# Selective scan of a Mamba block: one of four u*B products on GpSimd, relu of the step sizes on VectorE, the delta*x products on GpSimd

### What does this kernel compute?

```python
delta = jax.nn.softplus(dt @ dt_proj_w.T + dt_proj_b)
A = -jnp.exp(A_log)
dA = jnp.exp(jnp.einsum('bld,dn->bldn', delta, A))
dBx = (delta * xs)[..., None] * Bm[:, :, None, :]
def step(h, inp):
    dA_t, dBx_t, C_t = inp
    h = dA_t * h + dBx_t
    y = jnp.einsum('bdn,bn->bd', h, C_t)
    return (h, y)
h0 = jnp.zeros((b, D_INNER, D_STATE), x.dtype)
_, ys = lax.scan(step, h0, (dA.transpose(1, 0, 2, 3), dBx.transpose(1, 0, 2, 3), Cm.transpose(1, 0, 2)))
y = ys.transpose(1, 0, 2) + xs * D_skip
```

### What was edited?

For the last of the four blocks, `u * B` is made on GpSimd, between its two products with C; VectorE's product covers three blocks. For GpSimd, ScalarE copies B from `psB` to one of two buffers in SBUF (`Bs`), one step ahead; VectorE's product and TensorE's next spread wait for that copy too. The relu of the step sizes moves from ScalarE to VectorE (`add` the bias, `max` with 0, from PSUM), and `u = delta * xs` of the first three blocks from VectorE to GpSimd.

```diff
--- before.py
+++ after.py
@@ -328,6 +328,7 @@
         free = wparts[:, :, :, :, :].rearrange("p s w q n -> p (s w q n)").bitcast(F32)
         u = free[:, 0:DB * MN].rearrange("p (d n) -> p d n", d=DB)
         Cs = [free[:, DB * MN + i * MW:DB * MN + (i + 1) * MW] for i in range(4)]
+        Bs = [free[:, DB * MN + i * MW:DB * MN + (i + 1) * MW] for i in range(4, 6)]
 
         xnf = xn[:, :, :].rearrange("p t n -> p (t n)")
         zg = [xnf[:, 0:MN], xnf[:, MN:2 * MN], xT3[:, 0, 0:MN], xT3[:, 1, 0:MN]]
@@ -416,6 +417,9 @@
         m_delta = sem("m_delta")
         m_u = sem("m_u")
         m_b = sem("m_b")
+        m_bs = sem("m_bs")
+        m_dbp = sem("m_dbp")
+        m_abs = sem("m_abs")
         m_c = sem("m_c")
         m_cs = sem("m_cs")
         m_dA = sem("m_dA")
@@ -615,12 +619,29 @@
             for dst, key in ((mwin, "mwin"), (mwx, "mwx"), (mwdt, "mwdt"), (mwo, "mwo")):
                 pool.dma_start(dst, a[key]).then_inc(mw_in, DMA)
 
+            for d in range(DB - 1):
+                pool.wait_ge(m_delta, d + 1)
+                nc.gpsimd.tensor_tensor(u[:, d, :], delta[:, d, :], xs[:, d, :], ALU.mult).then_inc(m_u, 1)
+
+            def last_times_b(k):
+
+                c, n = divmod(k, DS)
+                pool.wait_ge(m_bs, k + 1)
+                if c and n == 2:
+                    pool.wait_ge(m_y, c)
+                nc.gpsimd.tensor_tensor(dBx[k % 2][:, DB - 1, :], u[:, DB - 1, c * MW:(c + 1) * MW], Bs[k % 2], ALU.mult)\
+                    .then_inc(m_dbp, 1)
+
+            pool.wait_ge(m_u, DB)
+            last_times_b(0)
             for k in range(NC * DS):
 
                 pool.wait_ge(m_cs, k + 1)
                 if k >= 2:
                     pool.wait_ge(m_acc, k - 1)
                 for h in range(2):
+                    if h and k + 1 < NC * DS:
+                        last_times_b(k + 1)
                     b = slice(2 * h, 2 * h + 2)
                     pool.wait_ge(m_h, DB * k + 2 * h + 2)
                     nc.gpsimd.tensor_tensor(hC[k % 2][:, b, :], hS[k % 2][:, b, :],
@@ -921,6 +942,7 @@
                 c, n = divmod(k, DS)
                 if k:
                     pe.wait_ge(m_db, k)
+                    pe.wait_ge(m_bs, k)
                 nc.tensor.matmul(psB[:, 0:MW], ident[0:48, DR + n:DR + n + 1].broadcast_to([48, P]),
                                  dbc[:, c * MW:(c + 1) * MW], start=True, stop=True).then_inc(m_b, 1)
                 if k:
@@ -1223,10 +1245,9 @@
                 for c in range(NC):
                     n = slice(c * MW, (c + 1) * MW)
                     act.wait_ge(h_done, i + 1)
-                    last = nc.scalar.activation(delta[:, d, n], psH[i % H_BANKS][:, 0:MW], ACT.Abs, bias=mdb[:, d:d + 1])
-                    nc.scalar.activation(u[:, d, n], psH[i % H_BANKS][:, 0:MW], ACT.Relu, bias=mdb[:, d:d + 1]).then_inc(h_used, 1)
+                    nc.scalar.activation(delta[:, d, n], psH[i % H_BANKS][:, 0:MW], ACT.Abs, bias=mdb[:, d:d + 1]).then_inc(m_abs, 1)
                     i += 1
-                own(last)
+                act.wait_ge(m_abs, (d + 1) * NC)
                 own(nc.scalar.activation(delta[:, d, :], delta[:, d, :], ACT.Exp, scale=-1.0))
                 for j in range(len(QUADS)):
                     m = len(QUADS) * d + j
@@ -1250,8 +1271,18 @@
                 act.wait_ge(m_h, DB * (k + 1))
                 nc.scalar.activation(carry[:, n * DB:(n + 1) * DB], hS[k % 2][:, :, MW - 1], ACT.Copy).then_inc(m_carry, 1)
 
+            def copy_b(k):
+
+                act.wait_ge(m_b, k + 1)
+                if k >= 2:
+                    act.wait_ge(m_dbp, k - 1)
+                nc.scalar.activation(Bs[k % 2], psB[:, 0:MW], ACT.Copy).then_inc(m_bs, 1)
+
+            copy_b(0)
             act.wait_ge(m_delta, DB)
             for k in range(NC * DS):
+                if k + 1 < NC * DS:
+                    copy_b(k + 1)
                 act.wait_ge(m_c, k + 1)
                 if k >= 4:
                     act.wait_ge(m_hc, 2 * (k - 3))
@@ -1792,6 +1823,10 @@
 
             for d in range(DB):
 
+                for c in range(NC):
+                    i = H0["mamba_dt"] + d * NC + c
+                    dve.wait_ge(m_abs, d * NC + c + 1)
+                    ts(u[:, d, c * MW:(c + 1) * MW], psH[i % H_BANKS][:, 0:MW], mdb[:, d:d + 1], 0.0, ALU.add, ALU.max).then_inc(h_used, 1)
                 for j, (_, c_) in enumerate(QUADS):
                     m = len(QUADS) * d + j
                     dve.wait_ge(sq_ready, m + 1)
@@ -1799,14 +1834,16 @@
                     dve.wait_ge(m_poly, m + 1)
                 tt(delta[:, d, :], prod, u[:, d, :], ALU.add).then_inc(m_delta, 1)
                 dve.wait_ge(m_delta, d + 1)
-                tt(u[:, d, :], delta[:, d, :], xs[:, d, :], ALU.mult).then_inc(m_u, 1)
+            tt(u[:, DB - 1, :], delta[:, DB - 1, :], xs[:, DB - 1, :], ALU.mult).then_inc(m_u, 1)
 
             def times_b(k):
+
+                dve.wait_ge(m_bs, k + 1)
                 c = k // DS
                 dve.wait_ge(m_b, k + 1)
                 if k == 0:
                     dve.wait_ge(m_u, DB)
-                tt(dBx[k % 2], u[:, :, c * MW:(c + 1) * MW], wide(psB[:, 0:MW], DB, MW), ALU.mult).then_inc(m_db, 1)
+                tt(dBx[k % 2][:, 0:DB - 1, :], u[:, 0:DB - 1, c * MW:(c + 1) * MW], wide(psB[:, 0:MW], DB - 1, MW), ALU.mult).then_inc(m_db, 1)
 
             def scan(k, d):
                 n, s = k % DS, DB * k + d
@@ -1840,6 +1877,7 @@
                 if k + 1 < NC * DS:
                     times_b(k + 1)
                 scan(k, 2)
+                dve.wait_ge(m_dbp, k + 1)
                 scan(k, 3)
             finish(NC - 1)
             first_weights_lo("f2", 0)
```

### Where does the old version spend its time?

The page is one execution under the profiler, slowest core; times in us unless marked ns, Lnnn a source line. Parts: engine busy times, 40 slices in busy tenths (PEclk is TensorE's granted clock), DMA queues, the critical chain, the costliest instruction groups (busy, mean ns, idle before and its releaser), DMA issues.

```text
span 1851.3 us, 22610 instructions
## 1 busy us (share of the span) xinstructions
PE 1449.7 (78%) x8406; PEld 1056.1 (57%) x8406; DVE 1315.3 (71%) x1881; ACT 795.6 (43%) x1356; POOL 617.5 (33%) x390
## 2 busy tenths in 40 slices
PE   2792777299798999759885878878797998389994
PEld 2572566285577888638531323333556777378883
DVE  7655667875636887576849999999655557478884
ACT  1001566106345777422366544445251112167771
POOL 8013355100103676400002666666200000237753
PEclk7695899698899999869885999999999999599997
DMA  5003456302104777511000000000130000357874
GB/s 213 1 23 105 149 190 221 111 7 71 60 27 158 244 254 245 186 44 37 1 0 0 0 1 0 1 1 0 44 145 18 1 0 24 110 187 249 257 235 141
DMA packets 72729, 174.05 MB, mean 94 GB/s; under 512 B 16898, under 2 KB 38524, under 8 KB 72108
## 3 DMA queue, kind: packets, MB, share of 16 engines
q1 hardware_dynamic: 60716, 132.24, 21.7%
q0 software_dynamic: 11904, 40.37, 6.4%
HBM read 152.71 MB, written 19.87 MB: 93 GB/s over the span
## 4 chain that ended last, share of the span: by engine, by line
PE 44%; DVE 32%; ACT 11%; issue 8%; DMA 3%; POOL 1%; ACTq 0%; SPq 0%; DVEq 0%; POOLq 0%
PE psY L811 12%; DVE work L1814 10%; PE psH L718 9%; PE psY L734 6%; PE psH L760 4%; PE psY L775 3%; ACT xn L1085 3%; PE psY L823 3%; DVE wparts L1362 3%; DVE work L1809 2%; ACT work L1068 2%; ACT wparts L1031 2%; DVE work L1482 1%; DMA xn<-zd_f 1%; DVE x L1519 1%
## 5 line engine op out<-in xcount | busy, mean ns | idle before, releaser
L718 PE MATMUL psH<-V,wparts 128*128 128x256 f16 x2160 | 259.7, 281 | 57.0 <-DVE wparts L1362 53.9
L626 POOL TENSOR_TENSOR work<-work,wparts 128x904 f32<-128x904 f32 x96 | 201.7, 2101 | 237.1 <-DVE work L1814 232.7
L718 PEld LDWEIGHTS psH<-V,wparts 128*128 128x128 f16 x2160 | 213.0, 100 | 98.7 <-DVE wparts L1362 61.5
L734 PE MATMUL psY<-wparts,work 128*128 128x256 f16 x2160 | 244.8, 273 | 2.9 <-DVE wparts L1362 2.9
L1482 DVE SCALAR_TENSOR_TENSOR work<-xn,work 128x512 f16<-128x512 f32 x180 | 140.8, 784 | 138.4 <-ACT work L1068 138.3
L734 PEld LDWEIGHTS psY<-wparts,work 128*128 128x128 f16 x2160 | 211.2, 98 | 28.6 <-DVE wparts L1362 3.7
L1085 ACT ACTIVATE xn<-psH,b 128x256 f32<-128x256 f32 x360 | 153.2, 488 | 157.3 <-PE psH L718 157.3
L944 PE MATMUL psH<-work,ident 128*128 128x452 f32 x384 | 175.5, 585 | 46.1 <-POOL work L626 31.9
L1814 DVE TENSOR_TENSOR_SCAN work<-psM,carry,work 128x452 f32<-128x452 f32 x192 | 206.6, 1134 | 0.4
L1244 ACT ACTIVATE psM<-adjT,mA 128x452 f32<-128x452 f32 x192 | 123.1, 642 | 153.6 <-DVE work L1814 153.6
L561 POOL DMA_INDIRECT V<-xd_f,gi x40 | 45.5, 1137 | 361.2 <-DVEq L1467 350.1
(11 more groups left out here) (276 smaller groups left out, 2413.7 us busy)
## 6 DMA issues: line engine op xcount, KB each, us to landing
stage<-in_w SPq DMA_DIRECT2D x102, 512.0 KB, 5.5
work<-in_w SPq DMA_DIRECT2D x36, 512.0 KB, 3.8
adjT<-in_w SPq DMA_DIRECT2D x36, 512.0 KB, 4.4
wparts<-in_w SPq DMA_DIRECT2D x18, 512.0 KB, 5.9
adjT<-in_adj SPq DMA_DIRECT2D x11, 677.0 KB, 17.2
adjT<-in_adj POOLq DMA_DIRECT2D x1, 7447.0 KB, 21.6
tmp<-in_b SPq DMA_DIRECT2D x30, 128.0 KB
b<-in_b SPq DMA_DIRECT2D x28, 128.0 KB
```

The source lines that it names most:

```text
L626: nc.gpsimd.tensor_tensor(hC[k % 2][:, b, :], hS[k % 2][:, b, :], Cs[k % 4].rearrange("p (o n) -> p o n", o=1).broadcast_to([P, 2, MW]), A ...
L718: last = nc.tensor.matmul(psH[i % H_BANKS][:, f % 2 * BLK:(f % 2 + 1) * BLK], wp[fb][:, s, 0, wq, (kk * fb + f) * P:(kk * fb + f + 1) * P] ...
L734: last = nc.tensor.matmul(psY[y % Y_BANKS][:, 0:D], hB[fb][s][hq][:, f, h * P:(h + 1) * P], wp[fb][:, s, 1, wq, f * D:(f + 1) * D], start= ...
```

### What were the times without the change?

| | |
|---|---|
| median of 3 runs | 1856.41 us (1855.7 to 1856.7) |
| the profiled execution | 1853.47 us, its span 1851.3 us |
| PE (TensorE matmul) busy over the span | 1449.7 us, 78% |
| DVE (VectorE) busy | 1315.3 us, 71% |
| ACT (ScalarE) busy | 795.6 us, 43% |
| POOL (GpSimd) busy | 617.5 us, 33% |
| 1000 to 1300 us of the span (scan) | busy in the middle 100 us: DVE 99.01, PE 82.03, POOL 64.84, ACT 48.84; granted clock 0.95 |
| 955 to 1000 us (step sizes) | busy of 45 us: DVE 39.46, ACT 38.93, PE 15.19, POOL 0.00; granted clock 0.50 |

### Did it help?

New time over old: 1.0416, so slower.

| | before | after |
|---|---|---|
| median | 1856.06 us | 1933.01 us |
| ratio | | 1.0416, 95% interval 1.0383 to 1.0449 |
| the profiled execution | 1853.47 us | 1927.63 us, its span 1925.8 us |

The kernel is 77 us slower. The direction was forecast, the size was not: 1868 us, range 1856 to 1880.

A forecast was written before the change was run, and what follows sets the result against it. The prediction took a loop of 6.31 us a step through VectorE, TensorE and ScalarE to bound the scan, and summed 1856.4 + 7.7 (loop) + 2 (clock) + 3.5 (first scan) - 1.8 (softplus stage) = 1868 us, range 1856 to 1880.

The forecast's parts named there:

- The direction: Whole kernel: slower than before by over 0.2%, given chance 0.77; within 0.2% 0.14, faster by over 0.2% 0.09.
- the last wait in a step: Scan loop: VectorE's unbroken work, 6.15 us a step, gives way to a loop through TensorE and ScalarE of 6.31 us.
- the term of 7.7 us for the loop: Scan loop: each step 0.16 us longer instead of 0.47 less, +7.7 us in the sum.
- its 1.1 us more: GpSimd in the scan: about 1.1 us added to 2 x 2.10 us a step; 5.3 us still fits.
- about 3.5 us once before the first scan: Before the first scan: the same chain of product, spread, copies and decay costs about 3.5 us once.
- The step that failed: Scan: 2 us added for stretches at TensorE's lower clock, where the spread takes 1.84 us instead of 1.02.
- The small term with the wrong sign: Softplus (step-size) stage: ends about 1.8 us earlier, as ScalarE drops its relus and VectorE trades a product for three relus.
- The opposite case: Scan loop: B's copy hidden behind the two remaining scans, 22.6 us gained, about 1836 us; faster by over 0.2% given 0.09.

### Why the direction was right and the size wrong

**The main cause.** The kernel became 77 us slower because of where ScalarE's new copy of B stands in its queue. It is the copy for the next step, it stood ahead of the copy of C and of the first decay, and while it waited it did two things: it held the decays back, and it held back the copy of C, so that TensorE stood idle 1.08 us between its spreads of B and C. With the gap the granted clock of TensorE kept falling to its lower level in the scan (mean 0.76 in a stretch of 40 us where it had been 1.00), and a step on which it fell took 9.63 us in place of 6.42. The scan's 47 steps became 74.5 us longer: 13.2 us are the longer loop at full clock, and about 60 us are slow steps, some 47 of them within the three chunks of tokens and some 12 at the chunks' starts. Three kernels show it. With one more matmul of zeros in the gap and all else kept, the ratio to the kernel before was 1.0177 and not 1.0416, and the clock 1.00 in the same stretch. With C copied first, then B, then the decays, the gap was gone, a step took 6.00 us, the clock was 1.00 and the ratio 1.0033. With the copy of B moved behind the first decay a step took 5.68 us, the clock was 1.00 and the ratio 0.9954.

**What held.** The prediction said that the last wait in a step would change hands, from VectorE's own work to a loop of product, spread of B, copy of B, copy of C, decay and two scans. The trace has it, with the scans waiting 84.6 us for decays in all. The loop was put at 6.31 us a step, 0.16 more than before, and takes 6.42 to 6.43 at full clock. Up to the decay's start the links were right (0.91 us from the end of the spread, counted as 0.92); the scan began 0.77 us after the decay's start, where 0.68 had been counted, and the two scans took 2.13 us and not 2.10. So the term of 7.7 us for the loop was too small even at full clock and should have been about 13. The direction was no luck: with the gap filled and the clock at 1.00 within the chunks, the kernel was still slower, ratio 1.0177.

**What held as well.** VectorE's product by B became 0.47 us shorter (2.01 to 1.54 us), and GpSimd has room for its 1.1 us more: with the copy moved behind the first decay the step took 5.68 us, with all of GpSimd's work in it. The loop was to cost about 3.5 us once before the first scan, and VectorE stood idle 3.66 us there.

**The step that failed.** The prediction gave the granted clock 2 us, for the stretches at the lower level that the kernel before already had. It cost about 60. Those stretches, at the chunk starts, cost some 12, and new falls within the chunks, for which the sum had no term, some 47. I took the clock of the kernel before as a property of the stage, and looked only at the spread's 1.02 against 1.84 us. Two things were missed. First, the same queue order that delays the decay delays the copy of C, which opens a gap on TensorE that was not there. Second, TensorE's round with this gap, 1.02 + 1.08 + 0.95 + 3.30 = 6.35 us from start to start, is nearly as long as the loop of 6.42, so it has 0.07 us of slack: at the lower clock the sums of 3.30 us take 6.14 us and the next spread of B, behind them in TensorE's queue, starts 3.3 us after the product that it needs, right in the loop. So what the lower clock costs is not the longer spread alone but also the longer work that stands ahead of it.

The Trainium skill, "TensorE: Matmul & The Clock Gate", section "HAM oscillation — how this bites in real kernels", tells of a kernel whose clock falls back in every round of its loop, as TensorE waits for DMA in each. The trace after agrees in kind, though the wait is 1.08 us for ScalarE: the steps of 9.63, 7.93 and 6.42 us come round about every 24 us. It fits only in part: with B's copy kept and GpSimd's product taken away, the gap was the same 1.07 us and TensorE less busy, and the clock held 1.00 for most of the scan (that kernel took 1913.74 us in its one execution; of the 51 us that its scan lost, 35 were the steps of 6.90 us at full clock). There TensorE had finished its sums 0.55 us before the next spread of B, and not 0.07. What sets off a fall at 6.42 us a step and not at 6.90 stays open, and so does whether the matmul of zeros helped by closing the gap or by making TensorE busier.

**The small term with the wrong sign.** The step-size stage was to end 1.8 us earlier. From its first matmul to the first B product it took 47.57 us before (950.67 to 998.24) and 50.06 after (947.46 to 997.52), 2.5 us longer. VectorE's first polynomial step did start 1.2 us earlier, as ScalarE had no relus ahead of it. But the last three of the four blocks took about 1.2 us more each (11.0 us in place of 9.77), as VectorE's first polynomial step of the block, with both inputs in SBUF, hardly moved until GpSimd's product of the block before was over: 2.77 us in place of 1.57. The step-size part alone gave a ratio of 1.0010 (0.9999 to 1.0022), which as a time is not clear of noise.

**The opposite case.** The prediction named about 1836 us for a copy of B that is hidden behind the two remaining scans. That was not far from what the kernel can do: with the copy behind the first decay it took 1844.84 us beside 1853.67 us for the kernel before. Most of the rest went at the chunk starts, at the lower clock, with steps of 8.18, 9.03 and 9.05 us.

### What carries over to other kernels?

When work is added to an engine that runs its queue in order, ask what its wait holds back behind it, for each of the instructions that follow, and on every engine that waits for those; here one move of two lines down the queue turned a ratio of 1.0416 into 0.9954. Add up TensorE's own round with its new gaps: if it comes near the step's length, as 6.35 us of 6.42 here, the clock is part of the path, and a fall also costs what stands in TensorE's queue ahead of the wanted matmul, here sums of 6.14 us in place of 3.30. A product moved from VectorE to GpSimd can cost VectorE time when its next instruction reads two SBUF operands, here 1.2 us for a product of 3.05 us.

### What did the runs show of the hardware?

- TensorE given more work made the kernel faster: with a 1.03 us matmul of zeros in each gap, ratio 1.0177 against 1.0416, clock 1.00 against 0.76 in the same 40 us.
- The busy share of TensorE did not tell the clock: 34.47 of 40 us busy with the clock at 0.76, partly because slow matmuls count as busy for longer, and 30.27 of 40 us busy with the clock at 1.00 in the kernel that kept B's copy but not GpSimd's product.
- VectorE's 1356-wide step with two SBUF inputs took 2.73 to 2.77 us beside GpSimd's product of two SBUF inputs, against 1.57 us alone, and ended 1.43 us after it in all six cases of two traces; the B product of one SBUF and one PSUM input, beside GpSimd's product by C, kept its 1.54 us. The Trainium skill, "SBUF — State Buffer", section "SBUF: two separate sides", calls the port pair that VectorE and GpSimd share an exclusive lock, held for a whole instruction, which VectorE needs for two SBUF inputs; the 2.77 us and the undisturbed 1.54 us agree.
